# Causal mask of transposed attention scores by GpSimd on the exponentials instead of by TensorE matmuls, in a fused audio tower on one core

**Profile.** How to read it: one execution, slowest core, us unless ns; L and a number is a source line. 1 busy time by engine, 2 the same in 40 slices (tenths; PEclk the granted TensorE clock), 3 DMA queues, 4 the chain that set the end, 5 groups by cost and what they waited for, 6 DMA issues and landing times.

```text
span 738.6 us, 11604 instructions
## 1 busy us (share of the span) xinstructions
PE 678.4 (92%) x4536; PEld 417.3 (57%) x4536; DVE 483.7 (65%) x1071; ACT 308.4 (42%) x442; POOL 104.0 (14%) x153
## 2 busy tenths in 40 slices
PE   4799988997999999999979999999989879997994
PEld 2357564553465566675654555765655435764673
DVE  0975659659878588885567865884764394736622
ACT  1332211751547526335338542246226635364240
POOL 4005230110006025000040002310002200020000
PEclk9999998999999999999999999999999969998898
DMA  5400183036220000632300020007410200000002
GB/s 156 131 0 1 41 210 95 3 86 166 65 64 2 0 26 10 166 88 63 96 0 1 3 64 1 1 3 192 122 33 3 64 1 2 2 2 0 2 2 62
DMA packets 30242, 37.55 MB, mean 51 GB/s; under 512 B 4877, under 2 KB 29657, under 8 KB 30062
## 3 DMA queue, kind: packets, MB, share of 16 engines
q1 hardware_dynamic: 30190, 36.83, 19.4%
HBM read 20.48 MB, written 16.34 MB: 50 GB/s over the span
## 4 chain that ended last, share of the span: by engine, by line
PE 76%; DVE 11%; ACT 5%; DMA 4%; issue 2%; POOL 1%; SPq 0%; ACTq 0%; DVEq 0%; POOLq 0%
PE acc L718 15%; PE ps L625 12%; PE ps L702 7%; PE ps L645 7%; PE ps L680 5%; PE ps L658 4%; PE ps L649 4%; DVE m L1164 3%; PE ps L662 3%; PE ps L636 3%; PE ps L672 3%; PE ps L705 3%; PE ps L698 2%; DVE m L1160 2%; PE ps L699 2%; DMA out_dram<-h 2%
## 5 line engine op out<-in xcount | busy, mean ns | idle before, releaser
L907 ACT ACTIVATE pt<-ps 125x750 f32<-125x750 f32 (+4 forms) x168 | 105.0, 656 | 123.5 <-PE ps L702 61.6
L680 PE MATMUL ps<-ks,qs 96*128 96x500 bf16 (+3 forms) x384 | 88.9, 322 | 12.0 <-DVE m L1164 4.8
L702 PE MATMUL ps<-qs,ks 98*128 98x250 bf16 (+3 forms) x384 | 89.0, 308 | 6.2 <-DVE h L1218 1.9
L1160 DVE TENSOR_REDUCE m<-ps 125x1 f32<-125x625 f32 (+1 forms) x96 | 78.9, 866 | 22.5 <-PE ps L682 22.0
L625 PE MATMUL ps<-cv,W 128*128 128x375 f32 x288 | 93.0, 480 | 0.1
L1164 DVE TENSOR_REDUCE m<-ps 125x4 f32<-125x500 f32 (+2 forms) x72 | 70.7, 1021 | 20.8 <-PE ps L682 20.6
L705 PE MATMUL ps<-mask_k,idb 125*128 125x125 bf16 x360 | 74.5, 223 | 0.0
L625 PEld LDWEIGHTS ps<-cv,W 128*128 128x128 f32 x288 | 53.7, 189 | 36.3 <-issue 2.1
L911 ACT ACTIVATE pt<-ps 125x1000 f32<-125x1000 f32 (+1 forms) x72 | 59.7, 865 | 24.0 <-PE ps L705 23.8
L718 PE MATMUL acc<-pt,vaug 125*32 125x250 f32 (+3 forms) x960 | 66.9, 391 | 0.1
L702 PEld LDWEIGHTS ps<-qs,ks 98*128 98x128 bf16 x384 | 36.8, 99 | 49.4 <-issue 14.7
(11 more groups left out here) (191 smaller groups left out, 1117.0 us busy)
## 6 DMA issues: line engine op xcount, KB each, us to landing
stackd<-parts SPq DMA_DIRECT2D x16, 281.2 KB, 3.9
qs<-stackd SPq DMA_DIRECT2D x8, 562.5 KB, 4.8
ks<-stackd SPq DMA_DIRECT2D x8, 562.5 KB, 6.6
stackd<-parts SPq DMA_DIRECT2D x8, 421.9 KB, 3.5
stackd<-parts SPq DMA_DIRECT2D x16, 140.6 KB, 3.8
qs<-stackd SPq DMA_DIRECT2D x8, 281.2 KB, 3.7
ks<-stackd SPq DMA_DIRECT2D x8, 281.2 KB, 5.0
xin<-x_dram SPq DMA_DIRECT2D x3, 562.5 KB
```

The costliest lines, as they stand in the source:

```text
L680: nc.tensor.matmul(d[0:WL, c + s:c + e], qs[0:STACK, SLOT[g], h + k, P * i:P * i + WL], ks[0:STACK, SLOT[g], h + k, s:e], start=True, stop ...
L702: mm = nc.tensor.matmul(d[0:WL, c + s:c + e], ks[:, SLOT[g], h + k, P * i:P * i + WL], qs[:, SLOT[g], h + k, s:e], start=True, stop=not diag)
L907: ins = nc.scalar.activation(pt[:, i % 2, h, a0:T], ring(b, key)[0:P, C0 + a0:C0 + T], ACT.Exp, scale=HD ** -0.5 if st == "F" else DH ** -0.5)
L1160: ins = nc.vector.tensor_reduce(m3[:, n % 2, c:c + 1], ring(b, key)[0:P, C0:C0 + z0], AX.X, ALU.max)
```

**Old kernel.**

- median of 3 runs: 736.93 us (736.75 to 741.0)
- the profiled execution's own time: 740.34 us
- its span: 738.6 us
- PE busy: 678.4 us (92%), 4536 matmuls
- VectorE (DVE), ScalarE (ACT), GpSimd (POOL) busy: 483.7 us (65%), 308.4 us (42%), 104.0 us (14%)
- mask matmuls of `s2` (L705): 360, mean 223 ns
- mean granted clock: 0.963

**Task.**

```python
# x: (4, 750, 192)
def attn(x, w_attn, b_attn, w_proj, b_proj):          # h = h + attn(layernorm(h)), H = 12, D = 16
    q, k, v = jnp.split(jnp.einsum('btc,oc->bto', x, w_attn) + b_attn, 3, axis=-1)   # then (B, H, T, D)
    att = jnp.einsum('bhqd,bhkd->bhqk', q, k) * (1.0 / math.sqrt(D))
    att = jnp.where(causal, att, -jnp.inf)
    att = jax.nn.softmax(att, axis=-1)
    y = jnp.einsum('bhqk,bhkd->bhqd', att, v)
    return jnp.einsum('btc,oc->bto', y, w_proj) + b_proj

def ffn(x, ...):                                      # h = h + ffn(layernorm(h)), E = 3, HD = 64
    for e in range(E):
        ve = x @ Wv[e] + bv[e]                        # e == 0: q goes through a 3-tap convolution
        att = jnp.einsum('btd,bsd->bts', qe, ke) / math.sqrt(HD)
        att = masked_softmax(att, keys > rows)        # causal
        ys.append(jnp.einsum('bts,bsd->btd', att, ve))
    return (ys * w_e[..., None]) @ Wp + bp            # w_e: top-2 gate weights
```

**Change tried.** The masking matmul of the transposed scores (`mask_k`) goes. After the last exponential of each key tile, GpSimd runs an affine_select over the diagonal block of `pt` (125 keys x 125 queries, for 4 heads or one) that writes zeros where the key is behind the query, and `pv` waits for that select in place of the exponential. The first input and the first weights are loaded over two queues, the second issued by ScalarE; TensorE does 32 matmuls on constants first, ScalarE one Tanh on a constant. The last sequence's output is stored pair by pair of tiles after each add, its last tile from ScalarE's queue. The merged order is a new one, with the same lanes. Most of `ORDER` is cut here.

```diff
 RING = 3
+WARM = 32
...
+def last_of_tile(key):
+    return [k for k in steps(key[0], "s2", key[2]) if k[3] == key[3]][-1]
...
 ORDER = merged("""
-m7 n2 m16 n3 m n4 m n8 m4 n8 m5 n m21 n4 m7 n m13 n3 m4 n6 s9 b s5 m2 t2 s5 m s e s e s e s e s3 e v e2 s e2 s e
...
-v e v2 e2 v2 e v e v e v e v2 o v o9
+m8 n m12 n m3 n3 m2 n6 m3 n4 m n6 m n4 m4 n m21 n4 m8 n2 m9 n m3 n m3 n m n4 s14 m t2 s2 m s3 e s e2 s e s e s
+e2 b s e s3 v e s e v e2 t v e t v e m v e n8 v n e3 v e n4 e3 n v e2 n2 v e2 n2 v2 e2 l n11 m4 s6 n m2 s3 n s5
...
+e f s2 v e s2 v e v e t2 v e v f5 o e v2 e v e v e v e v e v o e v2 e v e v e v e v2 o v o8
 """)
 
...
-N_CONSTS, N_MADE = 7, 4 + len(CONSTS)
+N_CONSTS, N_MADE = 6, 3 + len(CONSTS)
...
-        mask_k = sb("mask_k", [P, P + 1], BF16)
...
+        causal = {"A": tally("causal_A", NG * NT), "F": tally("causal_F", E * NT)}
...
+        def weights(queue, sem_, o, width, to=None, pieces=range(4)):
+
+            to = o if to is None else to
+            for n in pieces:
+                p0, p1, plane, a, k = ((0, KH, 0, 0, 0), (KH, KA, 0, 0, 1), (0, KB, 1, KA - KH, 1),
+                                       (KB, KA, 1, KA - KH, 1))[n]
+                queue.dma_start(W[p0:p1, plane, to:to + width], w96[a:a + p1 - p0, k, o:o + width]).then_inc(sem_, 16)
+
...
-                        sp.dma_start(source[b][:, :, :], one(x, b).rearrange("o (n p) d -> p (o n) d", p=P)
+
+                        n = NT // 2 if b == 0 else NT
+                        sp.dma_start(source[b][:, 0:n, :], one(x, b)[:, 0:P * n].rearrange("o (n p) d -> p (o n) d", p=P)
                                      ).then_inc(x_in.of(b), 16)
...
+                    elif what == "st" and b == B - 1:
+
+                        for n in range(NT // 2):
+                            sp.wait_ge(*emptied_at(b, ("F", "p2", n)))
+                            own = (n, n + 3)[:1 if n == NT // 2 - 1 else 2]
+                            sp.dma_start(one(out, b)[:, 0:P * (NT - 1), :].rearrange("o (n p) d -> p (o n) d", p=P)[
+                                :, own[0]:own[-1] + 1:3, :], h1[u][:, own[0]:own[-1] + 1:3, :]).then_inc(stored.sem, 16)
...
-                        weights(w_in, 0, DI)
-                        sp.dma_start(Cc[:, :], cols).then_inc(w_in, 16)
+                        weights(sp, w_in, 0, DI, pieces=(0, 1))
...
-            sp.wait_ge(stored.sem, 32 * (B + 1))
+            sp.wait_ge(stored.sem, 32 * B + 16 * NT // 2)
+            sp.wait_ge(stored_last, 16)
...
                     for s, e in cuts(a0, T) if heads == 1 else [(a0, T)]:
-                        diag = s == a0
                         dst = d[0:WL, c + s:c + e]
                         if st == "F":
                             nc.tensor.matmul(dst, ka[:, g, P * i:P * i + WL], qa[:, g, s:e], start=True, stop=False)
-                            mm = nc.tensor.matmul(dst, kb[:, g, P * i:P * i + WL], qb[:, g, s:e],
-                                                  start=False, stop=not diag)
+                            mm = nc.tensor.matmul(dst, kb[:, g, P * i:P * i + WL], qb[:, g, s:e], start=False, stop=True)
                         else:
                             mm = nc.tensor.matmul(d[0:WL, c + s:c + e], ks[:, SLOT[g], h + k, P * i:P * i + WL],
-                                                  qs[:, SLOT[g], h + k, s:e], start=True, stop=not diag)
-                        if diag:
-                            mm = nc.tensor.matmul(d[0:WL, c + a0:c + P * (i + 1)], idb[0:P, 0:WL],
-                                                  mask_k[:, 1 - (P * i - a0):P + 1], start=False, stop=True)
+                                                  qs[:, SLOT[g], h + k, s:e], start=True, stop=True)
                 return mm
...
+                        if b == 0:
+                            pe.wait_ge(x_half, 16)
...
-                        pe.wait_ge(*emptied_at(b, [k for k in steps(st, "s2", n) if k[3] == key[3]][-1]))
+                        pe.wait_ge(*causal[st].at(b, n * NT + key[3] + 1))
...
-            pe.wait_ge(consts, 1)
+
+            pe.wait_ge(consts, 2)
+            for n in range(WARM):
+                nc.tensor.matmul(acc[:, 0:128], idb[:, :], idb[:, :], start=True, stop=True)
             run()
...
+                        if b == 0 and n == 0:
+                            act.wait_ge(w_in, W_IN)
...
+                    elif what == "st" and b == B - 1:
+
+                        act.wait_ge(*emptied_at(b, F_END))
+                        act.dma_start(one(out, b)[:, P * (NT - 1):T - 1, :].rearrange("o p d -> p (o d)"),
+                                      h1[1][0:P - 1, NT - 1, :]).then_inc(stored_last, 16)
...
-            act.wait_ge(w_in, W_IN)
+            act.dma_start(xin[:, NT // 2:NT, :], one(x, 0)[:, P * NT // 2:T].rearrange("o (n p) d -> p (o n) d", p=P)
+                          ).then_inc(x_half, 16)
+            weights(act, w_in, 0, DI, pieces=(2, 3))
+            act.dma_start(Cc[:, :], cols).then_inc(w_in, 16)
+
+            act.wait_ge(consts, 1)
+            nc.scalar.activation(rl[:, 0, 0:1], idf[0:P, 0:1], ACT.Tanh)
...
+                    elif what == "s2" and key == last_of_tile(key):
+
+                        i = key[3]
+                        pool.wait_ge(*emptied_at(b, key))
+                        diag = pt[:, i % 2, 0:HG if st == "A" else 1, P * i:P * (i + 1)]
+                        nc.gpsimd.affine_select(out=diag, in_=diag, compare_op=ALU.is_ge, fill=0.0, base=0,
+                                                pattern=[[0, diag.shape[1]], [1, P]], channel_multiplier=-1
+                                                ).then_inc(causal[st].sem, 1)
...
-            for t in (idb, mask_q, mask_k):
+            for t in (idb, mask_q):
...
-            select(mask_k[:, :], -1, 1, -1, NEG)
```

More of the change, by code:

```diff
@@ new lines @@
+e2 b s e s3 v e s e v e2 t v e t v e m v e n8 v n e3 v e n4 e3 n v e2 n2 v e2 n2 v2 e2 l n11 m4 s6 n m2 s3 n s5
+v3 t2 n s3 n e4 m s m e2 s3 v e s2 e s2 e s3 e v e t2 e v e v e v n e n2 m e m4 n v n3 m v n e v2 m e2 m3 v m2
+v2 e3 v m2 b s2 e2 m v f5 e2 f5 m s m f s v e s2 f s2 f2 s2 f5 s2 f3 m3 f s2 f2 m f6 m2 f2 s4 f m s2 f3 m t f2
+m7 s2 m t v e v m e m s m e v n s m e2 v e m e m2 e2 s v t e m e s m3 v e2 s m v e t s2 v t e t m s m s2 m t m4
+v2 l m5 e2 v s2 v e s m2 v e s3 t m2 s3 v e m f v e s3 v2 e s e f v m v e v e s v e v e t s v2 e2 s v2 e t v e
@@ new lines @@
+s2 v e s v e v e2 s v s m e4 m2 v e2 v e2 s v e s e v e s2 v e m o2 s3 v2 o4 v m t v2 t s3 v2 f2 s e v b f3 e m2
+n f e n f3 e2 f3 e s2 f s f5 e f s3 f v f e2 f e f2 s3 v s f e2 f2 v t f e n3 f2 v2 e t e2 n3 f n3 s2 v n2 e3 v
+n3 e2 v e s4 e2 n3 v e2 f2 s2 v n t s2 v n4 e2 f2 n t s n s n2 f3 s f3 n s n4 v e s v t s3 n l s3 n4 e n6 s2 n
+v2 e v e n s v e n v e s3 v2 t e2 n3 s v2 e n2 t n2 t v e s v e v e s n2 s2 n2 t2 v e v n8 e v2 e n v n2 e v e v
+e v e4 v n3 e2 v e2 v e o e v e2 n o v n v e s2 e s4 o2 s2 n s v2 s2 o s2 n o n s v n2 t2 s2 v s4 v s2 v e2 v e2
@@ L234 @@
+f v e s e3 s4 v e2 f2 s v e2 t f2 v e t v e v e v e2 v e5 f2 v e2 f2 v e2 f3 v2 e2 f6 v3 f3 l f3 s7 f s7 f t f3
+b f6 s t e s2 e f s e2 s e4 f v e s e v s2 f e2 t f v e s2 v s e f s3 t v2 t s2 v e2 v2 f s2 v f v3 f5 e f v e v
+e t3 v e v e v e f5 v2 e v e v e f v e v e v e f6 v f v e v f2 e f v e v e f v f8 v s6 f t2 s6 f2 v e2 t2 o s2 v
+e f s2 v e s2 v e v e t2 v e v f5 o e v2 e v e v e v e v e v o e v2 e v e v e v e v2 o v o8
 """)
@@ L446, in audio_tower @@
         w_in = sem("w_in")
+        x_half = sem("x_half")
+        stored_last = sem("stored_last")
         w_all = sem("w_all")
@@ L595, in run @@
                         for t, to in ((0, 0), (1, 2), (2, 1), (3, 3)):
-                            weights(w_all, O_QK + KH * t, KH, O_QK + KH * to)
-                        weights(w_all, O_V, W96 - O_V)
+                            weights(sp, w_all, O_QK + KH * t, KH, O_QK + KH * to)
+                        weights(sp, w_all, O_V, W96 - O_V)
             run()
-            sp.wait_ge(stored.sem, 32 * (B + 1))
+            sp.wait_ge(stored.sem, 32 * B + 16 * NT // 2)
+            sp.wait_ge(stored_last, 16)
         @block.tensor
```

**Predicted.** The prediction took TensorE to bound the kernel where the change acts, with room on VectorE and GpSimd. From 736.9 us it took 18 (masks), 4 (start) and 3 (end), added 3 (select waits): about 715 us, range 704 to 728.

**Outcome.** Run time stayed within half a per cent, down by 0.45%.

Over 20 runs each, side by side, the kernel after takes 736.18 us (730.0 to 743.75) and the kernel before 738.86 us (736.75 to 743.59). The ratio is 0.9955, 95% interval 0.9936 to 0.9975: about 3 us faster, where 22 us were forecast. The ratio leaves out one execution of the kernel after, of 743.75 us, which lay over 1.5% above its fastest. The profiled execution of after, at 730.0 us (span 728.2 us), is the shortest of its 20, that of before (740.34 us) a longer one, so the two spans differ by more than the medians do.

The account below looks back on a forecast made before the run.

Parts of the forecast that it names:

- 18 us off for the masks' slots: On TensorE, 360 removed mask matmuls at 0.06 us per issue slot are about 21 us, taken as 18 for idle spots.
- 4 us at the start: At the kernel's start, two load queues, warm-up matmuls and an early Tanh should give 4 us.
- 3 us at the end: After the last add, the last stores carry a third of the data or less, so 3 us come off.
- 3 us back for waits on GpSimd: Selects between exponential and product: mostly covered by other matmuls in the merged order, charged 3 us.
- The forecast's own way to the other side: 144 products each waiting 0.3 us for selects in TensorE's stream: 43 us, giving 755 us; slower by over 1%, chance 0.05.
- The ends: 7 us: Start and end of the kernel together: 4 us from the start and 3 us from the last stores.

**Why the prediction was wrong.**

Forecast were 715 us: 18 us off for the masks' slots, 4 us at the start, 3 us at the end, 3 us back for waits on GpSimd. Measured were 736.18 us against 738.86 us.

**The main cause: the masks' removal is worth 12.3 us, and making room for GpSimd's select takes 13 us back, some 10 of them through the new order of work.** With the masks merely dropped, in the old order, the kernel takes 0.9833 of the time of before. With the selects in their place, in the new order, and the ends as before, it takes 1.0008. What is left is the change of the ends, which brings it to 0.9955. So the forecast's terms of 18, 7 and 3 us measured about 12, 4 and 13 us.

1. *TensorE is the bound, so 360 slots of 0.06 us are worth 18 us.* The mechanism held, the size did not. Dropping them in the old order took 17.8 us of busy time from TensorE and gave 5.4 us of idle time back: 12.3 us by the ratio. A TensorE that is busy 96% of a stretch still waits for other engines in many places, and these waits grew a little each. In the new order the same removal gives about 7 us (from 1.007 with masks to 0.9919 without masks and selects, less 0.005 for the ends).

2. *The select's delay costs 3 us in the merged order.* This is the step that failed, in what it left out. The delay is large: with the selects put into the old order the kernel takes 774.28 us, 47 us over the one without masks. The forecast's own way to the other side, 0.3 us for each of 144 products or 43 us, comes near that sum by luck: TensorE's matmuls stop for selects 30 times, 18.4 us in all and up to 2.2 us at once, and the rest is other idle time, such as one stop of 6.4 us for a normalisation whose powers stood behind selects on GpSimd, and 13.8 us more busy time, at a granted clock of 0.948 where it was 0.958. The new order takes most of the delay away: there the selects cost 0.0036, 2.7 us, about the 3 us forecast. But the order was counted as free, at nothing in the sum, and it is not: alone, with the masks still in place, it makes the kernel 0.7% slower, 5.2 us, and with the masks gone some 10 us (0.9919 for the new order without masks and selects, plus 0.005 for the ends, against 0.9833).

3. *Where the order's price sits.* The forecast had no term for this. The transposed scores wait for a transfer of the row maxima, a write to DRAM and a read back. With that wait taken away the kernel after gets 7.9 us faster and the kernel before 1.2 us, so 6.7 us of the 13, give or take some 4, are this wait and what comes with it.

   Two things lengthen it. The new order issues one write right behind a 562 KB store on the same queue: it then takes 5.44 us, and TensorE stops for 2.3 to 2.5 us there in all four traces with this order and this wait, where before the write went out ahead of the store, the read followed 2.17 us later, and nothing stopped. And the new order leaves less other work in front of the read: around 190 us write and read take about as long as before, and TensorE stops for 1.0 us where it stopped for 0.45 us. Where a write happens to be slow (3.3 and 3.6 us with no store near), stops of 3.0 and 1.9 us come of it; why such writes are slow stays open.

   In all TensorE's matmuls wait 3.7 us for the transfer in the profiled execution of after, which is its fastest, and 5.3, 8.8 and 10.8 us in three other kernels with this order, 1.6 us before. Of the kernel after's slower executions no trace is kept. The granted clock rises with the wait gone, to between 0.970 and 0.975 from between 0.946 and 0.973; which share of the 7.9 us is the clock's no run separates. With the 2.7 us of the selects that leaves some 3 us, of which the longer wait for GpSimd's gate product (1.1 us before, 3.0 us after) may be 2; the rest is open.

4. *The ends: 7 us.* About 4 us by the ratios (1.0008 to 0.9955), 1.9 us of them seen in the traces. At the start the early Tanh took a 1.28 us load of ScalarE's activation table, which the forecast had read as a copy, off the chain. But the input did not land sooner: at 10.25 us over two queues, at 9.01 us over one. The Trainium skill, "DMA: Bandwidth & Descriptors", section "Issuing engines are not separate DMA queues", says that transfers issued by different engines run on the same 16 DMA engines and interleave; the trace agrees, with a mean of 104 GB/s up to 10.25 us over two queues and 105 GB/s up to 9.01 us over one. The likely reason for the later landing is that other loads now travel beside the input: the next sequence's input is issued at 2.42 us and not at 5.96 us, a further load of weights at 2.78 us and not at 6.33 us. No run isolates it. The 32 warm-up matmuls ended at 6.11 us, at a granted clock of 1.00; TensorE then stood for 4.27 us, and the transposes ran at a granted clock of 0.50 and took 1.48 us, as long as before (1.50 us; 0.81 us late in the run). So the warm-up bought nothing here.

**What to carry to other kernels.**

When work is taken from the engine that bounds a kernel, measure the ceiling first by leaving the work out in the old order (here 12.3 us), then charge the replacement's delay at its place in each engine's in-order program (here 47 us), and the new order itself as a change of its own (here 5.2 us with the masks, some 10 us without them). When an order is merged anew, look at the transfers as well as at the engines: a small transfer that something waits for should not be issued behind a big one that nobody waits for, such as a store (here 2.4 us at one place). Here a warm-up of TensorE that ended 4.27 us ahead of the real work bought nothing.

**What the runs showed of the hardware.**

- A 4-head select over 500 fp32 elements a partition took 711 ns on GpSimd, one over 125 elements 355 ns; powers of two elements a partition took 0.7 us each, as long as the large select.
- A small DRAM write of the row maxima (11.7 KB) took 1.4 us in most places, up to 3.6 us in a few with no store near, and 5.3 to 5.5 us each time it was issued right behind a 562 KB store on its queue.
- Without the wait for that transfer the kernel before spread over 2.1 us in 10 executions (737.35 to 739.47 us), with it over 8.0 us in the 13 beside them; the kernel after over 2.0 us in 4 without it and 13.8 us in 20 with it. A wait that depends on other traffic also made the time uncertain.
- ScalarE's load of an activation table took 1.28 us; a Tanh on a constant issued early moved it to 3.27 us, where it cost nothing.
- TensorE's granted clock was 1.00 during 32 warm-up matmuls and 0.50 after a stop of 4.27 us; at 0.50 six transposes took 1.48 us, at 1.00 late in the run 0.81 us.
- With the selects in the old order TensorE had more idle time (98.2 us against 65.6) and the granted clock was 0.938 to 0.948 in four executions, where it was 0.958 to 0.961 with the masks merely dropped.
